# Routing tokens to experts: list operands made in quarters, one of two products on GpSimd

## The chip, the cores and the metric

The kernel runs on one core of a Trainium2 chip. The metric is the device time of one execution, in microseconds (us). TensorE is written PE in profiles, its weight loads PEld, VectorE DVE, ScalarE ACT, GpSimd POOL, SyncE SP.

## The reference

Sixteen samples of 36 image patches and 128 text tokens, width 192, pass one attention block and then one mixture-of-experts block. What the change touches is the routing of the second:

```python
v = jnp.clip(x @ v_w + v_b, -V_MAX, V_MAX)          # feeds a recurrence along the tokens
logits = x @ gate_w + gate_b                        # 8 experts
probs = jax.nn.softmax(logits, axis=-1)
topv, topi = jax.lax.top_k(probs, K)                # K = 2
topv = topv / jnp.sum(topv, axis=-1, keepdims=True)
comb = jnp.sum(topv[..., None] * jax.nn.one_hot(topi, E, dtype=x.dtype), axis=2)
h = jax.nn.gelu(jnp.einsum('bnd,edf->bnef', x, w1) + b1)
y = jnp.einsum('bnef,efd->bned', h, w2) + b2
ffn_out = jnp.einsum('bne,bned->bnd', comb, y)
```

The kernel computes only the two chosen experts of each token.

## The kernel before, in words

Tokens lie 128 to a slot, in 24 slots (`SLOTS`; three for each of eight pairs of samples); each token has two choices, so there are 48 columns of choices. Sorted by expert and padded, the choices fill 48 tiles (`TILES`) of 128 rows. The kernel has one hand-written instruction order for each engine; semaphores tie them together.

**Around the change, VectorE** (lines 1443 to 1548) works as follows. It takes the last logits from PSUM (L1380) and finds the best two experts (`best`, L1386, L1389). Then, in order: `vtok` and `vsel` (L1449 to L1457, the clipped `v` laid out for the recurrence, signals `v_ready`); the difference of the two logits (L1459, `gap_ready`; ScalarE answers with its exponential, `ratio_ready`); casts of the indices (L1461); two constants in bf16 (L1462, L1463); the one-hot choices (L1465, L1469, `choices_ready`). TensorE answers with two matmuls that count, for each choice, how many of the same expert come before it (L1042, L1044, `ranks_psum`). From these VectorE works out the position of every choice (L1481 to L1512): `lohi_f`, the row within a tile and the tile times 128.

**The list operands.** `where` (L1516, 128 x 2304, 2304 = 48 choices x 48 tiles) marks the tile of each choice; `carry` holds, side by side, `where` times the token's number plus one (`code`, L1519) and `where` times the gate weight (`wk`, L1520); after both VectorE signals `carry_ready`. `pick` (L1525, four instructions of 128 x 1536, `CUTS` = 4, each signals `pick_ready`) marks the row within the tile. TensorE multiplies `pick` by `carry` for the 48 choices and adds up in bank 6 (L1066, 48 matmuls that the profile shows as 96; `lists_psum`). The sum is, for each row of each tile, the token's number plus one and its weight. `where` and `pick` lie in the buffer `rows`, over x2, whose last use is its store to DRAM (L327 on SP, `x2_stored0`, `x2_stored1`); `carry` lies in `vx`. L1528 to L1533 work out the expert of each tile (`eid_ready`).

**Lists.** VectorE copies bank 6 to `lists` (L1536), marks unused rows (L1538), forms `from_row` in float (L1539), then `to_row` (L1541) and the integer `from_row` (L1542, `lists_ready`). GpSimd waits for this and gathers the rows of the first four tiles with indirect DMAs (L421). For each tile TensorE transposes the gathered rows (L1077, L1078), VectorE copies them (L1678, L1680), TensorE does the first layer (L1085, L1089), ScalarE the activation (L696), TensorE the second layer (L1111), VectorE and ScalarE bias and weight (L1715, L714), and GpSimd adds the rows to `planes` in DRAM by `to_row` (L434). ScalarE copies each tile's first-layer weights ahead of time (L684), after `eid_ready`. VectorE does the recurrence of `v` beside the tiles (`beside`).

**TensorE's order before** is: rank matmuls; the twelve small matmuls of the recurrence's input (L1053, L1055, wait for `v_ready`, signal `v_psum`); 24 idle matmuls of 384 columns (`keep_clock(bank[3], 24)`, shown as 48 at L735), which do nothing but keep the engine at work; the wait for `carry_ready`; the list matmuls; the expert tiles. GpSimd, before the gathers, has had nothing to do since its last product (L410).

```python
pe.wait_ge(s["carry_ready"], 1)
for n in range(2 * SLOTS):
    if n % per == 0:
        pe.wait_ge(s["pick_ready"], n // per + 1)
```

Of the kernel before, what the change touches and what calls it, by code (L numbers as in the profile page):

```python
# [5 lines left out]
B, CH, IMG, PATCH = 16, 3, 96, 16  # L6
# [11 lines left out]
NE, FF = 8, 768  # L18
# [7 lines left out]
SLOTS = 3 * PAIRS  # L26
# [60 lines left out]
def early_fusion_block(nc, a, out):  # L87
# [10 lines left out]
    with ctx:  # L98
# [272 lines left out]
        def _(pool):  # L371
# [43 lines left out]
            for w in range(2):  # L415
                pool.wait_ge(s[f"x2_stored{w}"], 8 * PAIRS)
            pool.wait_ge(s["plane_cleared"], 16)
            pool.wait_ge(s["lists_ready"], 1)

            def gather_rows(t):  # L420
                pool.indirect_dma_start(out=xg[:, t % AHEAD, :], out_offset=None, in_=x2_rows,  # L421
                                        in_offset=bass.IndirectOffsetOnAxis(ap=from_row[:, t:t + 1].bitcast(U32),
                                                                            axis=0)).then_inc(s[f"xg_in{t % AHEAD}"], 16)
# [3 lines left out]
            for t in range(TILES):  # L427
                if t + AHEAD < TILES:
                    pool.wait_ge(s["xgT_psum"], 1 + t + 1)
                    gather_rows(t + AHEAD)  # L430
                pool.wait_ge(s["y2_ready"], 2 + t + 1)
                if t:
                    pool.wait_ge(s[f"plane_written{(t - 1) % 4}"], 16 * ((t - 1) // 4 + 1))
                pool.indirect_dma_start(out=planes,  # L434
                                        out_offset=bass.IndirectOffsetOnAxis(ap=to_row[:, t:t + 1].bitcast(U32), axis=0),
                                        in_=y2[:, t % 4, :], in_offset=None, compute_op=ALU.add).then_inc(s[f"plane_written{t % 4}"], 16)
# [293 lines left out]
        def _(pe):  # L730
# [316 lines left out]

            pe.wait_ge(s["v_ready"], 1)
# [10 lines left out]

            keep_clock(bank[3], 24)  # L1060
            per = 2 * SLOTS // CUTS
            pe.wait_ge(s["carry_ready"], 1)
            for n in range(2 * SLOTS):
                if n % per == 0:
                    pe.wait_ge(s["pick_ready"], n // per + 1)
                last = nc.tensor.matmul(bank[6][:, 0:2 * TILES], pick[:, n, :], carry[:, n].rearrange("p c t -> p (c t)"),  # L1066
                                        start=n == 0, stop=n == 2 * SLOTS - 1)
            last.then_inc(s["lists_psum"], 1)
# [51 lines left out]
        def _(dve):  # L1120
# [319 lines left out]
            ch.done(V.memset(vsel[:, :, :], 0.0))  # L1440
            ch.sync()
# [7 lines left out]
            ch.done(V.tensor_scalar(vtok[:, :], lg[:, :, NE], -3.0, 3.0, ALU.max, ALU.min))  # L1449
            ch.sync()  # L1450
            vt = vtok[:, :].rearrange("p (i k) -> p i k", k=3)
            for half in range(2):
                at = B * half
                V.tensor_copy(vsel[:, 2 * half, at:at + B].rearrange("p (i b) -> p i b", b=2), vt[:, :, 0:2])
                for b in range(2):
                    last = V.tensor_copy(vsel[64 * b:64 * b + 64, 2 * half + 1, at:at + B].rearrange("p (i b) -> p i b", b=2)[:, :, b],
                                         vt[64 * b:64 * b + 64, :, 2])  # L1457
            last.then_inc(s["v_ready"], 1)
# [3 lines left out]
            V.tensor_copy(beforeb[:, :], C("before"))  # L1462
            ch.done(V.memset(onesb[:, :], 1.0))  # L1463
# [50 lines left out]
            for w in range(2):  # L1514
                dve.wait_ge(s[f"x2_stored{w}"], 8 * PAIRS)
            ch.done(V.tensor_tensor(where[:, :, :], lohi_f[:, 1, :].unsqueeze(2).to_broadcast([128, 2 * SLOTS, TILES]),  # L1516
                                    C("steps").unsqueeze(1).to_broadcast([128, 2 * SLOTS, TILES]), ALU.is_equal))
            ch.sync()
            V.tensor_tensor(carry[:, :, 0, :], where[:, :, :], C("code").unsqueeze(2).to_broadcast([128, 2 * SLOTS, TILES]), ALU.mult)  # L1519
            V.tensor_tensor(carry[:, :, 1, :], where[:, :, :],  # L1520
                            wk[:, :, :].rearrange("p k s -> p (k s)").unsqueeze(2).to_broadcast([128, 2 * SLOTS, TILES]),
                            ALU.mult).then_inc(s["carry_ready"], 1)
            per = 2 * SLOTS // CUTS
            for n in range(CUTS):
                V.tensor_tensor(pick[:, per * n:per * (n + 1), :], lohi_f[:, 0, per * n:per * (n + 1)].unsqueeze(2).to_broadcast([128, per, 128]),  # L1525
                                C("iota128").unsqueeze(1).to_broadcast([128, per, 128]), ALU.is_equal).then_inc(s["pick_ready"], 1)
# [7 lines left out]

            dve.wait_ge(s["lists_psum"], 1)
            ch.done(V.tensor_copy(lists[:, 0:2, :], bank[6][:, 0:2 * TILES].rearrange("p (c t) -> p c t", c=2)))  # L1536
            ch.sync()
            ch.done(V.scalar_tensor_tensor(lists[:, 2, :], lists[:, 0, :], 0.0, C("away"), ALU.is_equal, ALU.mult))  # L1538
            ch.done(V.tensor_scalar(lists[:, 3, :], lists[:, 0, :], -1.0, 0.0, ALU.add, ALU.max))  # L1539
            ch.sync()  # L1540
            ch.done(V.scalar_tensor_tensor(to_row[:, :], lists[:, 0, :], -1.0, lists[:, 2, :], ALU.add, ALU.add))  # L1541
            V.tensor_copy(from_row[:, :], lists[:, 3, :]).then_inc(s["lists_ready"], 1)  # L1542
# [309 lines left out]
```

## Time and profile before

| | us |
|---|---|
| median of three runs | 612.64 |
| lowest and highest | 610.85, 613.18 |
| the profiled execution | 612.09 |
| its span | 610.3 |
| PE, DVE, ACT, POOL busy | 534.5, 365.0, 295.0, 171.1 |
| mean granted clock of TensorE | 0.962 of full |

The profiled execution's time is 1.8 us longer than its span, for what lies around the instructions. Times in views count from the start of the span. A row of a timeline shows start and duration; rows of one engine can overlap by about 0.1 us, since the next instruction is taken in while the last one drains. Merged rows (x4) run from the first start to the last end.

### The profile page before, as it was taken

The page shows a single profiled execution, that of the slowest core. Times are in us where ns is not written, and L with a number is a line of the kernel's source. Part 1 is how long each engine was busy: PE and PEld are TensorE (multiplying, and loading weights), DVE is VectorE, ACT ScalarE, POOL GpSimd, SP SyncE. Part 2 cuts the span into 40 slices and gives each one's busy share as a digit, 9 for nine tenths or more (in the row PEclk, how much of TensorE's full clock was granted, in tenths as well). Part 3 has the DMA queues.
Part 4 walks back from the last instruction along what each step waited for, and adds up shares of the span by engine and source line. Part 5 has one row for each costly group of instructions (what it writes and reads, how often), then busy time and mean ns, then how long its engine had stood idle before and what let it go on. Part 6 is the DMA issues. An engine that isn't in the chain of part 4 may idle for free.

```text
span 610.3 us, 12307 instructions
## 1 busy us (share of the span) xinstructions
PE 534.5 (88%) x4076; PEld 438.5 (72%) x4077; DVE 365.0 (60%) x1090; ACT 295.0 (48%) x718; POOL 171.1 (28%) x133
## 2 busy tenths in 40 slices
PE   0999996898988889999997969999999999999940
PEld 0987993454545667777664659999999999999940
DVE  3397796675746787777567933545575345445423
ACT  0002313556666455555431025766767766766710
POOL 0003850111201000000000031655555655555530
PEclk9997997999999999999998988999999999999985
DMA  8755000000000000000297011233224232233229
GB/s 228 274 233 181 1 1 0 1 1 1 1 2 1 1 2 22 20 21 22 71 403 278 0 27 21 39 45 46 39 41 52 41 45 45 39 44 47 34 26 287
DMA packets 28131, 40.95 MB, mean 67 GB/s; under 512 B 5990, under 2 KB 25740, under 8 KB 27528
## 3 DMA queue, kind: packets, MB, share of 16 engines
q1 hardware_dynamic: 15484, 28.15, 13.0%
q0 software_dynamic: 9216, 9.44, 10.6%
q10 hardware_dynamic: 3390, 2.85, 1.6%
q8 instruction: 21, 0.34, 0.2%
q14 instruction: 20, 0.16, 0.1%
HBM read 28.55 MB, written 11.87 MB: 66 GB/s over the span
## 4 chain that ended last, share of the span: by engine, by line
PE 67%; DVE 15%; DMA 5%; issue 4%; ACT 4%; ACTq 1%; POOL 1%; SPq 0%; DVEq 0%; POOLq 0%
PE bank L1111 15%; PE scores_ps L1085 5%; PE bank L1085 5%; PE bank L735 5%; PE scores_ps L1089 3%; PE bank L1089 3%; PE bank L821 3%; PE bank L760 2%; PE scores_ps L899 2%; DMA planes<-place_a,place_c 2%; DVE arena L1311 2%; PE bank L959 2%; PE bank L1066 2%; DVE rows L1168 2%; PE scores_ps L735 2%
## 5 line engine op out<-in xcount | busy, mean ns | idle before, releaser
L1111 PE MATMUL bank<-arena,vx 128*128 x576 | 106.2, 334 | 0.0
L434 POOL DMA_INDIRECT planes<-place_a,place_c x48 | 77.9, 1622 | 92.7 <-ACT place_a L714 80.0
L1111 PEld LDWEIGHTS bank<-arena,vx 128*128 128x128 f32 x576 | 92.3, 190 | 5.7
L684 ACT ACTIVATE arena<-arena 128x1158 f32 x48 | 56.0, 1169 | 62.6 <-ACT vx L696 36.6
L421 POOL DMA_INDIRECT rows<-x_rows,place_c x48 | 47.6, 992 | 100.2 <-DVE place_c L1542 85.9
L1715 DVE TENSOR_TENSOR place_a<-bank,place_a 128x192 f32<-128x192 f32 x48 | 17.2, 358 | 78.8 <-PE bank L1111 64.5
L696 ACT ACTIVATE vx<-scores_ps,arena 128x128 f32<-128x128 f32 x144 | 39.8, 376 | 24.0 <-PE scores_ps L1089 23.8
L696 ACT ACTIVATE vx<-bank,arena 128x128 f32<-128x128 f32 x144 | 39.8, 375 | 14.2 <-PE bank L1089 14.2
L735 PE MATMUL bank<-cst,ones 128*128 128x384 f32 x116 | 41.8, 500 | 0.0
L1311 DVE TENSOR_TENSOR arena<-scores_ps,cst 128x876 f32<-128x876 f32 x32 | 34.1, 1067 | 6.7 <-PE scores_ps L902 6.3
L1085 PE MATMUL scores_ps<-vx,arena 128*128 128x128 f32 x288 | 37.3, 281 | 0.0
L1085 PE MATMUL bank<-vx,arena 128*128 128x128 f32 x288 | 36.1, 275 | 0.0
L1085 PEld LDWEIGHTS scores_ps<-vx,arena 128*128 128x128 f32 x288 | 35.3, 198 | 0.0
L821 PE MATMUL bank<-place_c,arena 128*128 128x320 f32 (+1 forms) x96 | 32.1, 491 | 3.2 <-DVE arena L1269 3.2
L410 POOL TENSOR_TENSOR rows<-vx,place_a 128x360 f32<-128x360 f32 x8 | 6.4, 801 | 100.7 <-PE bank L926 81.9
L1085 PEld LDWEIGHTS bank<-vx,arena 128*128 128x128 f32 x288 | 34.2, 192 | 0.0
L1338 DVE RECIPROCAL arena<-arena 64x164 f32<-64x164 f32 x16 | 18.7, 1170 | 24.9 <-ACT arena L598 24.9
L380 POOL TENSOR_TENSOR rows<-rows,cst 108x1152 f32<-108x1152 f32 x8 | 17.2, 2165 | 57.9 <-ACT rows L452 57.9
L452 ACT ACTIVATE rows<-arena 108x1152 f32<-108x1152 f32 x8 | 9.2, 1162 | 48.8 <-DMA arena<-in_xwin_dram 29.4
L403 POOL TENSOR_TENSOR h<-h,attn_bias 128x576 f32<-128x576 f32 x8 | 12.4, 1556 | 63.1 <-DVE arena L1234 63.1
L899 PE MATMUL scores_ps<-rows,arena 32*128 32x256 f32 x192 | 22.6, 423 | 8.5 <-ACT arena L580 6.3
L735 PEld LDWEIGHTS bank<-cst,ones 128*128 128x128 f32 x116 | 21.1, 193 | 11.9 <-issue 1.3
(299 smaller groups left out, 1140.1 us busy)
## 6 DMA issues: line engine op xcount, KB each, us to landing
arena<-in_w_dram SPq DMA_DIRECT2D x1, 4632.0 KB, 22.0
arena<-in_w_dram SPq DMA_DIRECT2D x1, 4608.0 KB, 15.0
arena<-in_xwin_dram SPq DMA_DIRECT2D x1, 3888.0 KB
arena<-in_wpatch_dram SPq DMA_DIRECT2D x5, 729.0 KB
planes<-zero SPq DMA_DIRECT2D x1, 2688.0 KB, 9.9
x_rows<-rows SPq DMA_DIRECT2D x8, 288.0 KB, 3.3
arena<-planes SPq DMA_DIRECT2D x4, 576.0 KB, 6.3
cst<-in_consts_dram SPq DMA_DIRECT2D x1, 1045.5 KB, 6.2
```

Of the source, the lines that this page charges most:

```text
L421: pool.indirect_dma_start(out=xg[:, t % AHEAD, :], out_offset=None, in_=x2_rows, in_offset=bass.IndirectOffsetOnAxis(ap=from_row[:, t:t + ...
L434: pool.indirect_dma_start(out=planes, out_offset=bass.IndirectOffsetOnAxis(ap=to_row[:, t:t + 1].bitcast(U32), axis=0), in_=y2[:, t % 4, : ...
L684: A.activation(w1s[:, w, :], w1[:, ds(e * W1C, W1C)], ACT.Copy).then_inc(s["w1_copied"], 1)
L696: ins = A.activation(hT[:, w, 128 * c:128 * (c + 1)], bank[1 + 2 * w + c % 2][:, 128 * (c // 2):128 * (c // 2 + 1)], ACT.Gelu_apprx_tanh, ...
L735: nc.tensor.matmul(at[:, 0:384], ones[:, :], cst[:, 0:384], start=True, stop=True)
L821: ins = nc.tensor.matmul(bank[4 + n % 2][:, 0:TW], lhsT, wtok[at, f, :], start=late is None, stop=late is not None)
L899: nc.tensor.matmul(bank[r][:, 0:2 * NT], qk[at, 2 + c, q * L + NI:(q + 1) * L], qm[at, w, c, b].rearrange("p k n -> p (k n)"), start=True, ...
L1085: nc.tensor.matmul(bank[1 + 2 * w + c % 2][:, 128 * (c // 2):128 * (c // 2 + 1)], w1s[:, w, 128 * c:128 * (c + 1)], xgT[:, w, 0:128], star ...
L1089: last = nc.tensor.matmul(bank[1 + 2 * w + c % 2][:, 128 * (c // 2):128 * (c // 2 + 1)], w1s[lo:lo + 64, w, col:col + 128], xgT[lo:lo + 64 ...
L1111: last = nc.tensor.matmul(bank[5 + w][:, 0:D], hT[:, w, 128 * c:128 * (c + 1)], w2[:, c, ds(e0 * D, D)], start=c == 0, stop=c == FC - 1)
L1311: V.tensor_tensor(S[:, n % 2, :, 0:wide], scores_ps[:, :].rearrange("p (r n) -> p r n", r=STRIPS)[:, :, 0:wide], C("mask").unsqueeze(1).to ...
L1338: V.reciprocal(scale[0:32 * GRP], dev).then_inc(s["scale_ready"], 1)
```

## The change

- VectorE: the two bf16 constants go ahead of the last logits; `vtok` and `vsel` go from ahead of the routing to behind `eid_ready`. The lines between are moved as they are.
- `where`, `carry` column 0 and `pick` are made in four quarters, one after another, each of `where` signalling `where_ready`, each of `pick` `pick_ready`. `carry` column 1 is made by GpSimd, a quarter after each `where_ready`, signalling `weights_placed`. `carry_ready` is gone.
- TensorE: the lists come straight behind the rank matmuls and 14 idle matmuls; each quarter waits for `pick_ready` and `weights_placed`. The recurrence's matmuls follow, then 4 idle ones.
- `from_row` comes straight from bank 6 and signals `lists_ready` alone; `to_row` follows and signals `targets_ready`, for which GpSimd waits ahead of the first scatter.

```diff
@@ -414,6 +414,14 @@
 
             for w in range(2):
                 pool.wait_ge(s[f"x2_stored{w}"], 8 * PAIRS)
+            per = 2 * SLOTS // CUTS
+            weight = wk[:, :, :].rearrange("p k s -> p (k s)")
+            for n in range(CUTS):
+                at = slice(per * n, per * (n + 1))
+                pool.wait_ge(s["where_ready"], n + 1)
+                P.tensor_tensor(carry[:, at, 1, :], where[:, at, :], weight[:, at].unsqueeze(2).to_broadcast([128, per, TILES]),
+                                ALU.mult).then_inc(s["weights_placed"], 1)
+
             pool.wait_ge(s["plane_cleared"], 16)
             pool.wait_ge(s["lists_ready"], 1)
 
@@ -428,6 +436,8 @@
                 if t + AHEAD < TILES:
                     pool.wait_ge(s["xgT_psum"], 1 + t + 1)
                     gather_rows(t + AHEAD)
+                if t == 0:
+                    pool.wait_ge(s["targets_ready"], 1)
                 pool.wait_ge(s["y2_ready"], 2 + t + 1)
                 if t:
                     pool.wait_ge(s[f"plane_written{(t - 1) % 4}"], 16 * ((t - 1) // 4 + 1))
@@ -1045,6 +1055,16 @@
                              start=True, stop=True).then_inc(s["ranks_psum"], 1)
 
 
+            keep_clock(bank[3], 14)
+            per = 2 * SLOTS // CUTS
+            for n in range(2 * SLOTS):
+                if n % per == 0:
+                    pe.wait_ge(s["pick_ready"], n // per + 1)
+                    pe.wait_ge(s["weights_placed"], n // per + 1)
+                last = nc.tensor.matmul(bank[6][:, 0:2 * TILES], pick[:, n, :], carry[:, n].rearrange("p c t -> p (c t)"),
+                                        start=n == 0, stop=n == 2 * SLOTS - 1)
+            last.then_inc(s["lists_psum"], 1)
+
             pe.wait_ge(s["v_ready"], 1)
             for half in range(2):
                 step = 1 - 2 * half
@@ -1056,16 +1076,7 @@
                                             C("ident")[:, 64 * b:64 * b + NI][:, ::step], start=False,
                                             stop=half == 1 and b == 1, skip_group_check=True)
             last.then_inc(s["v_psum"], 1)
-
-            keep_clock(bank[3], 24)
-            per = 2 * SLOTS // CUTS
-            pe.wait_ge(s["carry_ready"], 1)
-            for n in range(2 * SLOTS):
-                if n % per == 0:
-                    pe.wait_ge(s["pick_ready"], n // per + 1)
-                last = nc.tensor.matmul(bank[6][:, 0:2 * TILES], pick[:, n, :], carry[:, n].rearrange("p c t -> p (c t)"),
-                                        start=n == 0, stop=n == 2 * SLOTS - 1)
-            last.then_inc(s["lists_psum"], 1)
+            keep_clock(bank[3], 4)
 
             pe.sem_inc(s["l1_psum"], 2)
             pe.sem_inc(s["xgT_psum"], 1)
@@ -1438,6 +1449,8 @@
             take_logits(LATE + 1)
             token_scales(PAIRS - 1)
             ch.done(V.memset(vsel[:, :, :], 0.0))
+            ch.done(V.tensor_copy(beforeb[:, :], C("before")))
+            ch.done(V.memset(onesb[:, :], 1.0))
             ch.sync()
             take_logits(LATE + 2)
             dve.wait_ge(s["logit_taken"], LATE + 2)
@@ -1446,6 +1459,78 @@
                 take_logits(g)
             dve.wait_ge(s["logit_taken"], 2 * PAIRS)
             best(3 * (PAIRS - 2), SLOTS)
+            V.tensor_tensor(wk[:, 0, :], m8[:, :, 1], m8[:, :, 0], ALU.subtract).then_inc(s["gap_ready"], 1)
+            for k in range(2):
+                ch.done(V.tensor_copy(ixf[:, k, :], ix[:, :, k]))
+            ch.sync()
+            ch.done(V.tensor_tensor(ohf[:, :, :], ixf[:, :, :].rearrange("p k s -> p (k s)").unsqueeze(2).to_broadcast([128, 2 * SLOTS, NE]),
+                                    C("iota8").unsqueeze(1).to_broadcast([128, 2 * SLOTS, NE]), ALU.is_equal))
+            ch.sync()
+            for k in range(2):
...
+            last.then_inc(s["choices_ready"], 1)
+
+            dve.wait_ge(s["ratio_ready"], 1)
...
+            ch.done(V.tensor_copy(lohi_f[:, :, :], lohi[:, :, :]))
+            ch.sync()
+            for w in range(2):
+                dve.wait_ge(s[f"x2_stored{w}"], 8 * PAIRS)
+            per = 2 * SLOTS // CUTS
+            for n in range(CUTS):
+                at = slice(per * n, per * (n + 1))
+                V.tensor_tensor(where[:, at, :], lohi_f[:, 1, at].unsqueeze(2).to_broadcast([128, per, TILES]),
+                                C("steps").unsqueeze(1).to_broadcast([128, per, TILES]), ALU.is_equal).then_inc(s["where_ready"], 1)
+                dve.wait_ge(s["where_ready"], n + 1)
+                V.tensor_tensor(carry[:, at, 0, :], where[:, at, :], C("code")[:, at].unsqueeze(2).to_broadcast([128, per, TILES]), ALU.mult)
+                V.tensor_tensor(pick[:, at, :], lohi_f[:, 0, at].unsqueeze(2).to_broadcast([128, per, 128]),
+                                C("iota128").unsqueeze(1).to_broadcast([128, per, 128]), ALU.is_equal).then_inc(s["pick_ready"], 1)
+
+            ch.done(V.tensor_tensor(ecmp[:, :, :], cnt[0:1, 1, :].unsqueeze(1).to_broadcast([1, TILES + 2, NE]),
+                                    C("tile8", 1).rearrange("p (t e) -> p t e", e=NE), ALU.is_le))
+            ch.sync()
+            ch.done(V.tensor_reduce(eidf[:, :], ecmp[:, :, :], AX.X, ALU.add))
+            ch.sync()
+            V.tensor_scalar(eid[:, :], eidf[:, :], NE - 1.0, None, ALU.min).then_inc(s["eid_ready"], 1)
+
             ch.done(V.tensor_scalar(vtok[:, :], lg[:, :, NE], -3.0, 3.0, ALU.max, ALU.min))
             ch.sync()
@@ -1456,90 +1541,14 @@
                     last = V.tensor_copy(vsel[64 * b:64 * b + 64, 2 * half + 1, at:at + B].rearrange("p (i b) -> p i b", b=2)[:, :, b],
                                          vt[64 * b:64 * b + 64, :, 2])
             last.then_inc(s["v_ready"], 1)
-            V.tensor_tensor(wk[:, 0, :], m8[:, :, 1], m8[:, :, 0], ALU.subtract).then_inc(s["gap_ready"], 1)
-            for k in range(2):
-                ch.done(V.tensor_copy(ixf[:, k, :], ix[:, :, k]))
-            V.tensor_copy(beforeb[:, :], C("before"))
-            ch.done(V.memset(onesb[:, :], 1.0))
...
-            ch.done(V.tensor_copy(lohi_f[:, :, :], lohi[:, :, :]))
-            ch.sync()
-            for w in range(2):
-                dve.wait_ge(s[f"x2_stored{w}"], 8 * PAIRS)
-            ch.done(V.tensor_tensor(where[:, :, :], lohi_f[:, 1, :].unsqueeze(2).to_broadcast([128, 2 * SLOTS, TILES]),
-                                    C("steps").unsqueeze(1).to_broadcast([128, 2 * SLOTS, TILES]), ALU.is_equal))
-            ch.sync()
-            V.tensor_tensor(carry[:, :, 0, :], where[:, :, :], C("code").unsqueeze(2).to_broadcast([128, 2 * SLOTS, TILES]), ALU.mult)
-            V.tensor_tensor(carry[:, :, 1, :], where[:, :, :],
-                            wk[:, :, :].rearrange("p k s -> p (k s)").unsqueeze(2).to_broadcast([128, 2 * SLOTS, TILES]),
-                            ALU.mult).then_inc(s["carry_ready"], 1)
-            per = 2 * SLOTS // CUTS
-            for n in range(CUTS):
-                V.tensor_tensor(pick[:, per * n:per * (n + 1), :], lohi_f[:, 0, per * n:per * (n + 1)].unsqueeze(2).to_broadcast([128, per, 128]),
-                                C("iota128").unsqueeze(1).to_broadcast([128, per, 128]), ALU.is_equal).then_inc(s["pick_ready"], 1)
-
...
-            V.tensor_scalar(eid[:, :], eidf[:, :], NE - 1.0, None, ALU.min).then_inc(s["eid_ready"], 1)
 
             dve.wait_ge(s["lists_psum"], 1)
+            V.tensor_scalar(from_row[:, :], bank[6][:, 0:TILES], -1.0, 0.0, ALU.add, ALU.max).then_inc(s["lists_ready"], 1)
             ch.done(V.tensor_copy(lists[:, 0:2, :], bank[6][:, 0:2 * TILES].rearrange("p (c t) -> p c t", c=2)))
             ch.sync()
             ch.done(V.scalar_tensor_tensor(lists[:, 2, :], lists[:, 0, :], 0.0, C("away"), ALU.is_equal, ALU.mult))
-            ch.done(V.tensor_scalar(lists[:, 3, :], lists[:, 0, :], -1.0, 0.0, ALU.add, ALU.max))
-            ch.sync()
-            ch.done(V.scalar_tensor_tensor(to_row[:, :], lists[:, 0, :], -1.0, lists[:, 2, :], ALU.add, ALU.add))
-            V.tensor_copy(from_row[:, :], lists[:, 3, :]).then_inc(s["lists_ready"], 1)
+            ch.sync()
+            V.scalar_tensor_tensor(to_row[:, :], lists[:, 0, :], -1.0, lists[:, 2, :], ALU.add, ALU.add).then_inc(s["targets_ready"], 1)
 
```

## Rows read from the trace of the kernel before

**Rows 1.** The page's chain of work that ended last, by engine.

```profile
PE 67%; DVE 15%; DMA 5%; issue 4%; ACT 4%; ACTq 1%; POOL 1%; SPq 0%; DVEq 0%; POOLq 0%
```

**Rows 2.** Busy time by stretch: us, PE, PEld, DVE, ACT, POOL, PEclk, DMA, GB/s.

```profile
380.00:400.00 20.00, 20.00 (x172) 18.70 (x171) 11.93 (x61) 13.66 (x36) 10.87 (x9) 1.00 0.29 45
```

**Rows 3.** The chain that ended last, in order of time: start us, us, what.

```profile
331.09 16.26 PE bank L735 x48
347.35 10.71 PE bank L1066 x96
...
359.93 2.79 DMA rows<-x_rows,place_c
...
362.86 0.38 PE scores_ps L1077
...
365.27 2.56 PE scores_ps L1085 x12
367.83 1.58 PE scores_ps L1089 x12
...
374.54 1.34 PE scores_ps L1085 x12
375.88 0.87 PE scores_ps L1089 x12
```

**Rows 4.** Timeline, 325 to 359 us: start us, us, engine, line, operation [idle before].

```profile
325.72 0.18 DVE L1449 TENSOR_SCALAR vtok<-arena 128x24 f32<-128x24 f32 x1
...
326.82 0.20 DVE L1459 TENSOR_TENSOR wk<-arena 128x24 f32<-128x24 f32 x1
326.94 0.26 DVE L1461 CAST ixf<-arena 128x24 f32<-128x24 uint32 x2
...
327.51 0.56 DVE L1465 TENSOR_TENSOR place_b<-ixf,cst 128x384 f32<-128x384 f32 x1
...
328.79 0.50 PE L1042 MATMUL bank<-ohb,beforeb 128*128 128x384 bf16 x1 [3.42 <-DVE ohb L1469]
...
336.79 2.56 DVE L1516 TENSOR_TENSOR rows<-place_b,cst 128x2304 f32<-128x2304 f32 x1
...
344.32 6.76 DVE L1525 TENSOR_TENSOR rows<-place_b,cst 128x1536 f32<-128x1536 f32 x4
...
352.18 0.18 DVE L1533 TENSOR_SCALAR eid<-eidf 1x50 int32<-1x50 f32 x1
353.32 2.23 ACT L684 ACTIVATE arena<-arena 128x1158 f32 x2 [26.04 <-DVE eid L1533]
...
358.84 0.18 DVE L1542 CAST place_c<-lists 128x48 int32<-128x48 f32 x1
```

**Rows 5.** Busy time by stretch, around two falls and one rise of PEclk.

```profile
328.00:329.00 1.00, 0.21 (x1) 0.13 (x2) 0.93 (x5) 0.00 (x0) 0.00 (x0) 0.91 0.84 296
332.00:333.00 1.00, 1.00 (x5) 0.54 (x4) 0.90 (x4) 0.00 (x0) 0.00 (x0) 0.89 0.07 25
362.00:363.00 1.00, 0.14 (x1) 0.17 (x2) 0.00 (x0) 0.00 (x0) 0.69 (x2) 0.97 0.07 25
```

**Rows 6.** The stores of x2: the line's issues, and the last one's landing (last column).

```profile
L327 SPq DMA_DIRECT2D x_rows<-rows x8: 359/360/426, 229.9 to 316.1; - x8
...
x_rows<-rows SPq DMA_DIRECT2D x1, 288.0 KB, 17.8
```

**Rows 7.** Timeline, 107 to 110 us: GpSimd and VectorE on SBUF operands at once.

```profile
107.30 1.41 POOL L403 TENSOR_TENSOR h<-h,attn_bias 128x576 f32<-128x576 f32 x1 [5.68 <-DVE arena L1234]
107.39 1.69 DVE L1278 SCALAR_TENSOR_TENSOR arena<-arena 128x328 f32<-128x328 f32 x1 [0.16 <-ACT arena L518]
...
109.19 0.48 DVE L1278 SCALAR_TENSOR_TENSOR arena<-arena 128x328 f32<-128x328 f32 x1
```

**Rows 8.** GpSimd's two-input forms with a broadcast: ns min/median/max, first and last start.

```profile
L410 POOL TENSOR_TENSOR rows<-vx,place_a x8: 797/800/810, 185.8 to 273.3; 128x360 f32<-128x360 f32 x8
...
L380 POOL TENSOR_TENSOR rows<-rows,cst x8: 2103/2112/2543, 46.8 to 74.2; 108x1152 f32<-108x1152 f32 x8
```

More of the change, by code:

```diff
@@ L1448, in _ @@
             best(3 * (PAIRS - 2), SLOTS)
-            ch.done(V.tensor_scalar(vtok[:, :], lg[:, :, NE], -3.0, 3.0, ALU.max, ALU.min))
-            ch.sync()
[L1451 to L1458, printed above, removed]
             V.tensor_tensor(wk[:, 0, :], m8[:, :, 1], m8[:, :, 0], ALU.subtract).then_inc(s["gap_ready"], 1)
@@ L1533, in _ @@
             V.tensor_scalar(eid[:, :], eidf[:, :], NE - 1.0, None, ALU.min).then_inc(s["eid_ready"], 1)
+            ch.done(V.tensor_scalar(vtok[:, :], lg[:, :, NE], -3.0, 3.0, ALU.max, ALU.min))
+            ch.sync()
+            vt = vtok[:, :].rearrange("p (i k) -> p i k", k=3)
+            for half in range(2):
+                at = B * half
+                V.tensor_copy(vsel[:, 2 * half, at:at + B].rearrange("p (i b) -> p i b", b=2), vt[:, :, 0:2])
+                for b in range(2):
+                    last = V.tensor_copy(vsel[64 * b:64 * b + 64, 2 * half + 1, at:at + B].rearrange("p (i b) -> p i b", b=2)[:, :, b],
+                                         vt[64 * b:64 * b + 64, :, 2])
+            last.then_inc(s["v_ready"], 1)
             dve.wait_ge(s["lists_psum"], 1)
+            V.tensor_scalar(from_row[:, :], bank[6][:, 0:TILES], -1.0, 0.0, ALU.add, ALU.max).then_inc(s["lists_ready"], 1)
             ch.done(V.tensor_copy(lists[:, 0:2, :], bank[6][:, 0:2 * TILES].rearrange("p (c t) -> p c t", c=2)))
```

## The prediction

> **What bounds the kernel now.** I read the page first. Its summary of the chain of work that ended last gives TensorE 67% and VectorE 15% [rows 1]: in most stretches TensorE sets the pace, in some VectorE does. Then I read the busy time by stretch. In the expert loop, 380 to 400 us, TensorE is busy for all 20.00 us [rows 2]; so whatever the change gains or loses ahead of that loop comes out of, or is added to, the end, unshortened. Last I read the chain in order of time around the edit, and VectorE's own timeline beside it. The chain calls 331.09 to 347.35 TensorE's (the idle matmuls that hold the clock), then the list matmuls for 10.71 us to 358.06 [rows 3]. That is only half true. Beside it VectorE works almost without a pause from 325.72 to 351.08 [rows 4], and the list matmuls wait for it: they need `carry_ready`, at 344.4, and a quarter of `pick`. So the stage is 11 us of VectorE making operands that nobody reads yet, followed by matmuls, then 0.96 us of list arithmetic, a gather whose first rows let a transpose start at 362.86, and two first-layer parts at a low clock.
>
> **Part 1: `vtok` and `vsel` go behind the lists, two constants ahead of the logits.** On the path to `choices_ready` this removes 326.82 - 325.72 = 1.10 us, and of the 0.31 us between the last cast (ends 327.20) and L1465 (327.51) all but the usual 0.03 of a wait: 0.28 [rows 4]. The two constants cost nothing where they now stand, since VectorE waits there for TensorE's logits. The two rank matmuls then start near 327.4 and no longer at 328.8; the clock was still whole at 327.4 (it falls late in the microsecond 328 to 329, mean 0.91) [rows 5]. Full speed would halve them; I take 0.25 us, with ends 0 and 0.3. Together 1.63 us: the first `where` starts at 336.79 - 1.63 = 335.16.
>
> **A wait that could appear.** `where` and the GpSimd products overwrite x2, so both wait for the last store of x2. It was issued at 316.1 and took 17.8 us [rows 6], landing at 333.9. That is 1.3 us before 335.16: no cost, but a cover thinner than the 2.9 us of before.
>
> **Part 2: quarters.** VectorE prices: 384 elements take 0.56 us (L1465), 2304 take 2.56 (L1516), hence 1.04 ns an element and 0.16 fixed; a quarter of `where` (576) is 0.76, with its wait 0.79. The quarter of `carry` column 0 follows it, fixed part mostly hidden: 0.67. A quarter of `pick` is 1.67 (6.76 us for four) [rows 4]. Sum 3.13 us a quarter, 12.6 us with the last drain: left alone, the last `pick` is ready at 347.8, against 351.1 before. The list matmuls take 10.71 / 4 = 2.68 us a quarter [rows 3], less than 3.13, so only the last quarter lies behind VectorE.
>
> **Part 3: GpSimd makes `carry` column 1.** The third full pass of VectorE (2.5 us) is gone, and this is included above. What is new is what it does to VectorE. The rows show it: while GpSimd ran a two-input operation from 107.30 for 1.41 us, the VectorE operation on two SBUF inputs that started at 107.39 took 1.69 us; the next one of the same shape took 0.48 [rows 7]. So 1.21 us were lost, all of GpSimd's time but 0.20: the two engines did not share, one stood still. Every operation of the new loop (`where`, `carry`, `pick`) has two SBUF inputs. The Trainium skill (GPSIMD Engine Reference, Key points) says that GpSimd shares its SBUF interfaces with VectorE and contends with VectorE instructions with two SBUF inputs; by that rule, which the trace bears out, a product made beside VectorE is a product in VectorE's time. Price of one product of 128x576 with a weight broadcast along the row: the two nearest forms with such a broadcast are 360 elements in 0.80 and 1152 in 2.11 us [rows 8], so 1.65 ns an element and 1.16 us for 576, of which 0.96 holds VectorE: I take 1.0, four times 4.0 us. The upper end is the 1.41 us of the same element count without that broadcast, 1.21 each, 4.8 in all; the lower is 0, if the handovers fall into gaps. I take 4.0 because the broadcast forms are the nearest. The skill's price (same page, Elementwise, side-by-side cycle accounting: 4497 ns for 2048 elements) would be an estimated 1.4 us for 576, and by it the end would come 1 us later. Who goes first at a handover hardly matters: VectorE's and GpSimd's times add up either way. So a quarter takes 4.13 us and the last `pick` or product ends at 351.8; plus 2.68 and 0.1 the lists are complete at 354.55, against 358.06: **3.5 us earlier** (part 1's 1.63 included).
>
> **Part 4: row numbers straight from the bank.** Before, `lists_ready` came at 359.02, 0.96 us after the last list matmul [rows 3, 4]. Now one operation stands between, about 0.24 us: **0.72 us**. `to_row` is made behind it and waited for by GpSimd only before the first scatter (the scatter's rows and order stay as they were); that scatter still waits for the first y2, ten microseconds later. What is queued behind GpSimd's new wait is just that scatter.
>
> **What moves behind.** `eid_ready` comes at about 351.8 + 1.36 = 353.1, before 352.36 [rows 4]. ScalarE's two weight copies follow it by 1 us and take 2.23 [rows 4]: done at 356.4, well before the first layer. `v_ready` follows at 354.25, and TensorE asks for it at 354.55: level, not late. No queue of SP is passed and no DMA is moved; the four gathers merely start earlier.
>
> **Part 5: the clock at the first tiles.** Before, TensorE sat idle for 4.8 us ahead of the first transpose, and the clock fell at 363 (mean 0.97 in 362 to 363) [rows 5]. The first tile's layer then took 2.56 + 1.58 us against 1.34 + 0.87 two tiles on [rows 3]: 1.93 lost, and I estimate 0.7 more on the transposes around it, from the 0.38 of the first. Now, behind the lists, the recurrence's matmuls (before, 1.5 of the 2.3 us from 328.79, where the rank matmuls begin, to 331.09, nearly all at half clock [rows 3, 4, 5]; about 0.9 at full) and eight idle ones at 16.26 / 48 = 0.34 us [rows 3] last from 354.55 to 358.1; the gather's rows allow the first transpose at 362.86 - 3.5 - 0.72 = 358.64. So the cover ends 0.5 us before it is needed, and the clock should hold: **2.6 us**, ends 0 and 2.9.
>
> **Sum.** 3.5 + 0.72 + 2.6 = 6.8 us. The profiled execution took 612.09 us (span 610.3), so 605.3. The median of the three runs, 612.64, lies 0.55 above the profiled one, within their own spread (610.85 to 613.18).
>
> **Rivals.**
> - **No hold-up.** If GpSimd's short rows fit between VectorE's reads, the 4.0 us come back: 601.3. The row at 107.39 speaks against it; for it is only that `where` and weight are broadcast patterns.
> - **Low clock at the end of the lists.** TensorE now waits up to 2 us before the first quarter and 4.13 - 2.68 = 1.4 us before each other. Idle stretches of 3.4 us (until 328.79) and 4.8 us (358.06 to 362.86) brought the clock down before [rows 3, 4, 5]; broken work of this kind isn't in the trace. If it is low when the lists end, the 2.6 are not gained, and cover of 1.5 + 8 x 0.68 = 6.9 us ends at 361.5, 2.8 us after the rows are there: 605.3 + 2.6 + 2.8 = 610.7.
> - **The slower side: the lists wholly at 1.2 GHz.** They then take 21.4 us from about 339.3, until 360.7, and with 6.9 us of cover behind, the first transpose comes at 367.6, 4.7 us later than before, at the same low clock: 616.8. It loses once the lists end later than about 356. Against it: at half speed a quarter is 5.4 us of matmuls in a pitch of 4.13, so the gaps close, and unbroken work from 328.8 brought the clock back by 333 [rows 5].
> - **The change doesn't do what it says.** "Beside" may be untrue wholly, with products slower than any form here; each 0.25 us in a product's hold costs 1.0. At 1.21 each the time is 606.1; only at 2.7 each is the whole gain gone.
>
> **How the numbers follow.** The forecast with its bounds (604.5 to 606.5) has 0.62; no hold-up 0.13; low clock at the end 0.13; the slower side 0.04; 0.08 lies between these. A measurement of this kernel can tell about 0.5% (3.1 us) from no change, so faster means below 609.0. Faster: 0.62 + 0.13 + 0.05 = 0.80; same 0.13 + 0.02 = 0.15; slower 0.05. The range runs from the no-hold-up case with its tolerance, 600.8, to 609.5, which leaves out most of the low-clock and all of the slower case.
>
> **What would show it.** In the changed profile: first `where` near 335.2; products of 1.1 to 1.4 us on GpSimd and, beside each, one VectorE operation longer by about 1.0; four `pick` quarters 4.1 apart, not 3.1; the last list matmul near 354.6; the first gather 0.9 us after it and a bit; granted clock 1.00 throughout 340 to 370 and the first tile's layer at 1.34 + 0.87. I am wrong if `pick` comes at a pitch of 3.1 (no hold-up), if TensorE waits for products and not for `pick`, or if the clock row shows 0.5 behind the lists.

## The result, and the profile after

| | us |
|---|---|
| before, median of 18 | 612.58 (610.56 to 613.66) |
| changed, median of 18 | 607.39 (604.26 to 611.30) |
| ratio | 0.9927, 95% interval 0.9907 to 0.9946 |
| changed, the profiled execution | 606.95, span 605.1 |

Faster by 4.5 us by the ratio and 5.2 by the medians, against 6.8 forecast for one execution. The changed kernel's times are spread over 7.0 us here, those of before over 3.1. Measured once more beside each other (e9 below), the two kernels are 7.3 us apart by the medians, with intervals that touch only between 0.9907 and 0.9910. The two intervals together run from 3.3 to 9.6 us, so the steps of the sum are read from the profiles.

The chain of work that ended last of the changed kernel, in order of time (start us, us, what):

```profile
325.59 0.18 DVE arena L1391
...
336.65 0.77 DVE rows L1520
337.44 0.76 DVE vx L1523
338.20 2.62 DVE rows L1524
340.82 0.68 DVE rows L1520
...
350.46 2.64 DVE rows L1524
353.10 0.04 issue
353.14 2.93 PE bank L1064 x24
356.10 0.22 DVE place_c L1546
356.36 0.83 issue
357.19 3.03 DMA rows<-x_rows,place_c
360.22 0.14 issue
360.35 0.30 PE scores_ps L1088
...
362.33 1.34 PE scores_ps L1096 x12
363.67 0.87 PE scores_ps L1100 x12
```

The idle matmuls and 10.71 us of list matmuls, which made up this part of the chain before [rows 3], are gone from it; VectorE's operands are the chain, with one quarter of list matmuls (x24) behind them. In this execution everything up to the last copy of logits came later: L1391 here starts at 325.59, the same copy (L1380) before at 324.02; of the change, only the two constants lie ahead of that copy. In the ten profiles of this document it starts between 322.6 and 325.6 us. So I count from that copy. The last row of the table holds the first two tiles' transposes and first layers.

| us from the last copy of logits to | before | changed | gained in the step | forecast |
|---|---|---|---|---|
| first `where` | 12.77 | 11.06 | 1.71 | 1.63 |
| end of the list matmuls | 34.02 | 30.47 | 1.84 (3.55 in all) | 3.5 in all |
| first transpose | 38.84 | 34.76 | 0.53 | 0.72 |
| first second-layer matmul | 48.08 | 41.46 | 2.54 | 2.6 |
| sum | | | 6.62 | 6.8 |

Behind the first second-layer matmul 238.2 us remain to the end of the span before, and 238.1 in the changed kernel: what was gained ahead of it arrives unshortened, and the 5.2 us between the two spans are these 6.62, less the 1.57 by which this execution reached the copy later, plus 0.15 of the rest.

Timeline of the changed kernel, one quarter (L1520 `where`, L1523 `carry` column 0, L422 the GpSimd product, L1524 `pick`, L1064 list matmuls of the quarter before):

```profile
340.75 0.75 DVE L1520 TENSOR_TENSOR rows<-place_b,cst 128x576 f32<-128x576 f32 x1
...
340.88 2.92 PE L1064 MATMUL bank<-vx,rows 128*128 128x96 f32 x24 [0.67 <-DVE rows L1524]
341.53 0.76 DVE L1523 TENSOR_TENSOR vx<-rows,cst 128x576 f32<-128x576 f32 x1
341.57 1.72 POOL L422 TENSOR_TENSOR vx<-rows,wk 128x576 f32<-128x576 f32 x1 [2.37 <-DVE rows L1520]
342.21 2.71 DVE L1524 TENSOR_TENSOR rows<-place_b,cst 128x1536 f32<-128x1536 f32 x1
344.84 0.74 DVE L1520 TENSOR_TENSOR rows<-place_b,cst 128x576 f32<-128x576 f32 x1
...
344.97 2.92 PE L1064 MATMUL bank<-vx,rows 128*128 128x96 f32 x24 [1.17 <-DVE rows L1524]
```

`where` starts 4.09 us apart. `pick` takes 2.71 us where four in a row had 1.67 each, 1.76 with their drain [rows 4]: 0.95 us lost. The row of GpSimd's product begins 0.04 us after `carry` column 0 and ends at 343.29, and `carry` ended at 342.29. Durations are all that the profile shows, and they fit one order: the product waits for `carry`, does its work in the 1.00 us after it, and `pick`, whose row has already begun, stands meanwhile. TensorE waits 1.17 us in front of each later quarter.

### The profile page after: what moved, and what is told of

It reads as the page before. It is cut to its first block, busy times and chain, and to the rows that moved or that the text cites. A ratio compares the mean times of both kernels' runs of the same rounds, so it can differ in the third digit from the quotient of the medians.

```text
span 605.1 us, 12295 instructions
## 1 busy us (share of the span) xinstructions
PE 529.6 (88%) x4064; PEld 434.5 (72%) x4065; DVE 367.5 (61%) x1094; ACT 294.9 (49%) x718; POOL 179.2 (30%) x137
## 4 chain that ended last, share of the span: by engine, by line
PE 61%; DVE 21%; DMA 5%; issue 5%; ACT 4%; ACTq 1%; POOL 1%; SPq 0%; DVEq 0%; POOLq 0%
PE bank L1122 16%; PE scores_ps L1096 5%; PE bank L1096 5%; PE bank L1100 3%; PE scores_ps L1100 3%; PE bank L831 3%; PE scores_ps L909 2%; DMA planes<-place_a,place_c 2%; DVE arena L1322 2%; PE bank L745 2%; PE bank L969 2%; DVE rows L1179 2%; DVE rows L1524 2%; PE bank L770 2%; DMA arena<-planes 1%
## 5 line engine op out<-in xcount | busy, mean ns | idle before, releaser
L745 PE MATMUL bank<-cst,ones 128*128 128x384 f32 x104 | 39.2, 514 | 0.0
L380 POOL TENSOR_TENSOR rows<-rows,cst 108x1152 f32<-108x1152 f32 x8 | 18.5, 2325 | 59.2 <-ACT rows L462 59.2
L1096 PEld LDWEIGHTS scores_ps<-vx,arena 128*128 128x128 f32 x288 | 34.0, 192 | 0.0
L1689 DVE COPY vx<-scores_ps 64x128 f32<-64x128 f32 x96 | 28.2, 294 | 1.3
```

Of the source, the lines that this page charges most:

```text
L745: nc.tensor.matmul(at[:, 0:384], ones[:, :], cst[:, 0:384], start=True, stop=True)
L1096: nc.tensor.matmul(bank[1 + 2 * w + c % 2][:, 128 * (c // 2):128 * (c // 2 + 1)], w1s[:, w, 128 * c:128 * (c + 1)], xgT[:, w, 0:128], star ...
L1689: last = V.tensor_copy(xgT[lo:lo + 64, j % 2, 128:256], bank[0][64:128, 128:256])
```

## The experiments

Medians of 6 to 10 executions, each beside the kernel before (e1 to e4 in one set, with 612.21 us for before; e6 to e9 in another, with 612.57; the changed kernel's first row comes from the set of the result). In these two sets the kernel before spreads over 6.7 and 5.8 us (610.17 to 616.88, 610.50 to 616.31), about as widely as the variants, so the scatter is not the change's alone. Since the times of one kernel spread over 3 to 8 us, verdicts on steps of a microsecond rest on the profiles, counted from the last copy of logits:

| us from the last copy of logits to | end of lists | first transpose | second layer | median | ratio to before, interval |
|---|---|---|---|---|---|
| changed (first profile) | 30.47 | 34.76 | 41.46 | 607.39 | 0.9927 (0.9907 to 0.9946) |
| e9, the same again | 30.48 | 34.79 | 41.59 | 605.27 | 0.9877 (0.9844 to 0.9910) |
| e1, products on VectorE | 29.34 | 33.62 | 41.90 | 606.47 | 0.9889 (0.9851 to 0.9926) |
| e2, products on ScalarE | 27.38 | 31.63 | 39.99 | 603.73 | 0.9848 (0.9808 to 0.9887) |
| e3, no idle matmuls behind | 30.48 | 34.72 | 44.22 | 609.27 | 0.9937 (0.9904 to 0.9971) |
| e4, more of them | 30.49 | 34.79 | 41.48 | 606.25 | 0.9911 (0.9881 to 0.9940) |
| e6, `vtok` first | 31.81 | 36.13 | 44.37 | 608.19 | 0.9918 (0.9888 to 0.9948) |
| e7, rows by way of `lists` | 30.48 | 35.23 | 41.92 | 606.55 | 0.9900 (0.9869 to 0.9931) |
| e8, ScalarE and more idle matmuls | 27.11 | 31.33 | 38.02 | 603.04 | 0.9836 (0.9806 to 0.9865) |

**Theory:** GpSimd's product stops VectorE for as long as it works, so moving it there costs more than it takes away; the gain comes from the quarters, the reordering and the kept clock. **Rival:** GpSimd's help is real, and `pick` is longer for a reason of its own.

### e1: the products back on VectorE, still in quarters

```diff
-                pool.wait_ge(s["where_ready"], n + 1)
-                P.tensor_tensor(carry[:, at, 1, :], where[:, at, :], weight[:, at]...
...
                 V.tensor_tensor(carry[:, at, 0, :], where[:, at, :], C("code")...
+                V.tensor_tensor(carry[:, at, 1, :], where[:, at, :], weight[:, at]...
```

> The gate-weight products go back to VectorE, still in quarters; GpSimd makes none. If the two engines exclude each other on SBUF operands (one product lengthens a VectorE pick from 1.67 to 2.63 us in the changed kernel), VectorE alone does a quarter in 0.79 + 0.67 + 0.67 + 1.67 = 3.80 us against 4.09 measured: last list matmul and end 1.2 us earlier than the changed kernel. If GpSimd's help is real and the longer pick has another cause (its own reads, or the wait), pick stays near 2.6 and a quarter takes 4.8: 2.6 us later.

Timeline of e1, one quarter (L1517 is the product, L1519 `pick`):

```profile
340.34 0.75 DVE L1513 TENSOR_TENSOR rows<-place_b,cst 128x576 f32<-128x576 f32 x1
341.13 0.76 DVE L1516 TENSOR_TENSOR vx<-rows,cst 128x576 f32<-128x576 f32 x1
341.80 0.75 DVE L1517 TENSOR_TENSOR vx<-rows,wk 128x576 f32<-128x576 f32 x1
342.47 1.75 DVE L1519 TENSOR_TENSOR rows<-place_b,cst 128x1536 f32<-128x1536 f32 x1
344.14 0.75 DVE L1513 TENSOR_TENSOR rows<-place_b,cst 128x576 f32<-128x576 f32 x1
```

The pitch is 3.80 us as forecast by the theory, and `pick` is 1.75 us again. The lists end 1.13 us sooner than in the changed kernel. The rival is out: taking the help away makes the stage faster. The product costs VectorE 0.67 us when it makes it, and 0.95 when GpSimd does. At the end of this profile the gain is not seen, since the clock fell (below). The median is 0.9 us below the changed kernel's first one and 1.2 above its second, so the time alone decides nothing. e1 also gives the price of the quarters by themselves: its lists end 34.02 - 29.34 = 4.68 us earlier than before, 1.71 of them by part 1, so the quarters with all products on VectorE are worth 2.97 us, and GpSimd's products take 1.13 of that away.

### e2: the products on ScalarE

```diff
+                act.wait_ge(s["where_ready"], n + 1)
+                for m in range(per * n, per * (n + 1)):
+                    last = A.activation(carry[:, m, 1, :], where[:, m, :], ACT.Copy, scale=weight[:, m:m + 1])
+                last.then_inc(s["weights_placed"], 1)
```

> The gate-weight products go to ScalarE, twelve 128x48 copies with a scale per partition for each quarter. If the hold-up is GpSimd's, pick is 1.67 us again, a quarter takes 3.13 to 3.2, and the end comes 3.7 us before the changed kernel (less up to 0.5 if ScalarE's last twelve end after the last pick). If any second engine reading the same rows slows VectorE, pick stays above 2.2 and the gain is under 1.5 us.

Timelines of e2, one quarter, VectorE and then ScalarE:

```profile
337.92 0.76 DVE L1519 TENSOR_TENSOR rows<-place_b,cst 128x576 f32<-128x576 f32 x1
338.71 0.76 DVE L1522 TENSOR_TENSOR vx<-rows,cst 128x576 f32<-128x576 f32 x1
339.39 1.75 DVE L1523 TENSOR_TENSOR rows<-place_b,cst 128x1536 f32<-128x1536 f32 x1
341.06 0.75 DVE L1519 TENSOR_TENSOR rows<-place_b,cst 128x576 f32<-128x576 f32 x1
```

```profile
338.71 2.81 ACT L682 ACTIVATE vx<-rows,wk 128x48 f32<-128x48 f32 x12 [0.32 <-DVE rows L1519]
341.84 2.81 ACT L682 ACTIVATE vx<-rows,wk 128x48 f32<-128x48 f32 x12 [0.32 <-DVE rows L1519]
```

ScalarE reads the same rows of `where` at the same time, and `pick` keeps its 1.75 us: the pitch is 3.14. ScalarE needs 2.81 us for what GpSimd does in 1.0, but VectorE doesn't wait for it; TensorE does, by 0.4 us behind the first and the last `pick`. The lists end 3.09 us sooner than in the changed kernel, not 3.7: ScalarE's last twelve end 0.4 us behind the last `pick`, and the clock fell while the lists ran (e8, where it didn't, ends them another 0.27 us sooner). With e1 this settles the cause of the longer `pick`: it is GpSimd beside VectorE, not any second engine on these rows.

### e3: no idle matmuls behind the recurrence's

```diff
             last.then_inc(s["v_psum"], 1)
-            keep_clock(bank[3], 4)
```

> The four idle matmuls behind the recurrence's matmuls are left out. If the 2.5 us of the first tiles come from the clock, TensorE now idles 3.5 us ahead of the first transpose, the granted clock falls to 0.5 in most executions, the first layer takes 2.56 + 1.58 again, and the end is 1.5 to 2.6 us later than the changed kernel. If the first tiles are faster for another reason, nothing moves.

The chain of e3, from the first transpose, and the busy time by stretch (us, then busy PE, PEld, DVE, ACT, POOL; the third number from the end is the granted clock):

```profile
357.40 0.30 PE scores_ps L1087
...
359.63 2.56 PE scores_ps L1095 x12
362.19 1.58 PE scores_ps L1099 x12
```

```profile
353.00:358.00 5.00, 1.39 (x16) 0.97 (x15) 1.91 (x10) 2.94 (x3) 3.10 (x3) 1.00 0.13 35
358.00:359.00 1.00, 0.03 (x1) 0.06 (x1) 0.80 (x3) 0.00 (x0) 0.69 (x2) 0.61 0.30 66
359.00:362.00 3.00, 3.00 (x14) 2.90 (x14) 0.88 (x3) 0.00 (x0) 1.37 (x2) 0.50 0.31 78
```

The clock falls in 358 to 359 and the first layer takes the 2.56 and 1.58 us of before [rows 3]. The lists end where they did; the second layer begins 2.76 us later. The mechanism of part 5 is shown, with its size: 2.5 to 2.8 us. The time moves the same way, by 1.9 us against the changed kernel's first median, with intervals that overlap.

### e4 and e9: where the scatter comes from

e4 has this edit; e9 is the changed kernel itself, without one.

```diff
-            keep_clock(bank[3], 4)
+            keep_clock(bank[3], 5)
...
             token_transpose(0, 0, 1, first=True)
+            keep_clock(bank[3], 1)
             token_transpose(1, 1, 1)
```

> One idle pair more behind the recurrence's matmuls (5 for 4) and one pair between the first and the second transpose. Theory: the changed kernel's executions lie between 604.3 and 611.3 us (those before between 610.6 and 613.7) because in some of them the clock still falls in the 2.5 us around the first transposes; then the upper ones come down, the median by 1 to 1.5 us. Rival: the scatter arises elsewhere (at the lists, or in the first 100 us); then nothing moves, or the 0.3 us of added matmuls show.

> The changed kernel itself beside the others, on their chip: 605 to 609 us, quarters 4.09 us apart. Another profile of it shows whether the clock falls elsewhere than in the first one (at the lists or at the first transposes), which is how the scatter of its times would come about.

The two expectations are partly answered. The median of e4 is 606.25 us (604.84 to 610.00). That is 1.1 us under the changed kernel's first median, as expected, but 1.0 over e9's 605.27 (604.37 to 607.82), and two of its ten are still above 609: the times don't show a gain by e4. The premise of that expectation, that the kernel before scatters less, didn't hold either (6.7 us in the same set). The profiles show where the clock falls. Busy time by stretch of e9, the changed kernel itself, at the lists:

```profile
332.00:335.00 3.00, 3.00 (x11) 1.77 (x10) 2.79 (x8) 0.00 (x0) 0.00 (x0) 1.00 0.04 12
...
336.00:342.00 6.00, 3.63 (x16) 3.08 (x15) 5.97 (x5) 0.00 (x0) 2.97 (x2) 0.73 0.00 0
343.00:350.00 7.00, 7.00 (x54) 7.00 (x54) 6.93 (x6) 0.00 (x0) 3.45 (x2) 0.82 0.00 0
350.00:365.00 15.00, 12.29 (x100) 9.95 (x100) 8.40 (x37) 5.17 (x9) 5.17 (x5) 1.00 0.14 34
```

and the list matmuls on TensorE's timeline, with the wait ahead of them (three quarters run together, x72):

```profile
338.92 11.43 PE L1064 MATMUL bank<-vx,rows 128*128 128x96 f32 x72 [2.37 <-DVE rows L1524]
```

Here the 14 idle matmuls ran at full clock, so they were over 2.37 us before the first quarter was ready; the clock fell as the list matmuls began, and these ran at half of it until it came back. TensorE is then busy for all of 343 to 350, works the delay off by the last quarter, and the lists end at 30.48 us, as in the first profile (30.47), where the clock had been low earlier, the idle matmuls had lasted longer, and the wait was 0.67. At this pitch of 4.09 us a fall at the lists costs nothing. A fall at the first transposes does. Chain and busy time of e1 there:

```profile
361.25 2.56 PE scores_ps L1088 x12
363.81 1.04 PE scores_ps L1092 x12
```

```profile
335.00:357.00 22.00, 18.95 (x129) 15.38 (x128) 20.46 (x41) 2.92 (x3) 1.04 (x1) 1.00 0.00 0
...
358.00:361.00 3.00, 1.16 (x6) 0.59 (x5) 0.88 (x3) 0.00 (x0) 2.39 (x3) 0.95 0.32 86
361.00:362.00 1.00, 1.00 (x7) 1.00 (x6) 0.68 (x3) 0.00 (x0) 0.70 (x2) 0.50 0.27 75
```

TensorE is busy for only 1.16 of those 3 us, since its eight idle matmuls end at 358.4, and the clock falls within the last of the three. From the first transpose to the second layer takes 8.28 us here, 8.36 in e2, 8.24 in e6; in the changed kernel's two profiles, e4, e7 and e8 it takes 6.69 to 6.80. So of six profiles with the changed kernel's cover (changed, e9, e1, e2, e6, e7), three lost 1.5 to 1.7 us, but neither of the two of the changed kernel itself. What decides it stays open. It isn't the length of the wait ahead of the first transpose: that was 0.67 to 0.73 us in the three that lost the clock, 0.70 and 0.71 in the changed kernel's two, and 1.16 in e7, which kept it.

A fall there can be one source of the scatter. Another is older: the last copy of logits itself starts 2.9 us apart in these profiles, for nearly the same instructions. In executions without a profile only the mean granted clock is known. Of the eighteen of the result, the six at 0.964 or 0.965 took 606.8 to 611.3 us and the six at 0.970 took 604.3 to 607.4; e9's six show no such order (the one at 0.969 took 607.82, the longest). Which part of the scatter is whose stays open.

### e6 and e7: two parts undone

```diff
             best(3 * (PAIRS - 2), SLOTS)
+            ch.done(V.tensor_scalar(vtok[:, :], lg[:, :, NE], -3.0, 3.0, ALU.max, ALU.min))
...
```

> vtok and vsel go back ahead of the routing; the two constants stay where the change put them. Theory: they are on the path to the choices and nothing hides them, so from the last logits to the first where takes 1.10 us more, and the end comes 1.1 us later than the changed kernel. Rival: the wait for the ranks or the clock hides part of it, and under 0.5 us shows.

The first transpose comes 1.37 us later than in the changed kernel (36.13 against 34.76), 1.1 expected; VectorE's copy of the rank matmuls' result starts 0.82 us after the choices, against 0.60 in the changed kernel, so the 0.25 us of part 1 for the rank matmuls at full clock went as well. The step is real and unhidden.

```diff
-            V.tensor_scalar(from_row[:, :], bank[6][:, 0:TILES], -1.0, 0.0, ALU.add, ALU.max).then_inc(s["lists_ready"], 1)
...
+            V.tensor_copy(from_row[:, :], lists[:, 3, :]).then_inc(s["lists_ready"], 1)
```

> from_row again comes out of lists in four steps ahead of lists_ready. Theory: 0.72 us from the last list matmul to the first transpose come back (3.5 rather than 4.3 us in the changed kernel, so 5.0), and the end is 0.7 later. Rival: the gather's start is held by something else (GpSimd's 0.9 us ahead of the first transfer), and nothing moves.

The chain of e7 behind the lists:

```profile
354.13 0.27 DVE lists L1546
...
354.98 0.11 DVE place_c L1552
...
355.96 2.75 DMA rows<-x_rows,place_c
```

VectorE's part grows by 0.7 us, but the first transpose comes only 0.44 to 0.47 later (35.23 against 34.79 and 34.76), because the first gathered rows take 2.75 us here, 2.79 before [rows 3], and 3.03 in the changed kernel. Most of that difference lies in GpSimd's own row for the first gather. Timelines of the changed kernel and of e7:

```profile
356.93 0.84 DVE L1555 TENSOR_TENSOR spec<-spec 128x192 f32<-128x192 f32 x3
357.19 1.34 POOL L429 DMA_INDIRECT rows<-x_rows,place_c  x1 [5.72 <-DVE place_c L1546]
```

```profile
355.04 0.84 DVE L1556 TENSOR_TENSOR spec<-spec 128x192 f32<-128x192 f32 x3
355.96 1.15 POOL L429 DMA_INDIRECT rows<-x_rows,place_c  x1 [6.45 <-DVE place_c L1552]
```

Where VectorE's three products of `spec`, each with two SBUF inputs, run beside the start of the first gather, its row takes 1.31 to 1.34 us (eight of the ten profiles). Where they have ended, it takes 1.15 (e7 and the kernel before). That accounts for 0.2 of the 0.24 to 0.28 us, if it is the cause: no run moves these products, so it is not shown.

### e8: ScalarE's products and more idle matmuls

As e2 and e4 together, with `keep_clock(bank[3], 17)` for 14 ahead of the lists.

> Products on ScalarE as before in these runs, with 17 idle matmuls for 14 ahead of the lists, 5 for 4 behind, and one between the first two transposes. Theory: from the last logits to the first second-layer matmul takes 37.9 to 38.3 us in every clock pattern (ScalarE alone, with the clock falling twice: 40.0); the time is 601.5 to 602.5. Rival: the idle matmuls ahead of the lists end too late where the clock is low for their first 3.4 us, and cost up to 1.5 us: nothing gained over ScalarE alone, 603.7.

Busy time by stretch of e8, 40 us around the routing:

```profile
325.00:365.00 40.00, 37.30 (x238) 29.06 (x240) 29.34 (x82) 20.05 (x66) 5.15 (x5) 1.00 0.19 60
```

The clock stays whole through the routing in this one profile, and the second layer begins 38.02 us after the last copy of logits, as expected: 3.44 better than the changed kernel, 1.97 better than e2. The profiled execution took 601.45 us; the median is 603.04 (601.45 to 604.28), 0.5 over the expected 601.5 to 602.5, ratio 0.9836. Behind the second layer's start 238.5 us remain here and 238.7 in e2, about half a microsecond more than in the changed kernel; why stays open. This version is faster than the kernel before, and than the changed kernel in the same set: all six of its executions lie below all six of e9 (604.37 to 607.82), though the intervals of the two ratios overlap by 0.0021. Whether it is better than e2 alone the medians (603.04 and 603.73) don't decide.

## Why the prediction was right

The forecast time was 605.3, with 604.5 to 606.5 as its bounds. The profiled execution (606.95) and the first median (607.39) lie above these bounds and inside the wider range to 609.5; e9's median (605.27) lies inside them. What came out is the mechanism and, counted from the last copy of logits, each step of the sum to within 0.2 us.

**Part 1** (1.63): 1.71 measured, and e6 gives 1.37 for the `vtok` part. **The wait for x2** did not appear. **Part 2 and 3** (a quarter of 4.13, lists 3.5 us earlier): 4.09 and 3.55. The step that carried this was the reading of one pair of rows [rows 7]: a VectorE operation lost 1.21 us beside 1.41 us of GpSimd. The Trainium skill's rule (GPSIMD Engine Reference, Key points) and e1 and e2 agree with it. The price of a product, 1.0 us of VectorE's time out of the two broadcast forms [rows 8], was measured at 0.95. The estimate that the prediction made from the Trainium skill's figure (GPSIMD Engine Reference, Elementwise, side-by-side cycle accounting), 1.4 us for 576 elements, was worked out wrongly: 4497 ns for 2048 elements gives an estimated 1.26 us in proportion, which holds VectorE for 1.06 and puts the end 0.2 us later, not 1 us. The trace shows 1.00 us of work for a product, less than both.

**Part 4** (0.72): VectorE's arithmetic is shorter by that (e7 adds 0.7 us of it back), but 0.53 arrived at the transpose; e7 gives 0.44 to 0.47. The step took the gather's duration as given, and it grew from 2.79 to 3.03 us.

**Part 5** (2.6): 2.54 in the first profile, 2.76 by e3. Here a chance was mis-sized rather than a term. I held the clock to be safe, with cover that ends "0.5 us before it is needed". It ended 0.7 us before, and that was no safe cover: in three of six profiles with the same cover the clock fell at the first transposes. The changed kernel kept it in both of its profiles, and with three of six this may be luck. The rival "low clock at the end of the lists" had a chance of 0.13 and a price of 5.4 us, for a clock already low when the lists end. No profile shows that. What the three show is a later fall, behind the cover, and it costs 1.5 to 1.7 us, since the clock comes back within the first layer and the idle matmuls run at full clock before it. How often it happens in the changed kernel, and whether it took part in the smaller gain of the first set (5.2 us by the medians, 7.3 in the set of e9), no run shows. In the first profile the difference between 6.62 us and the 5.2 of the spans is the later start, not the clock.

**The rivals.** No hold-up: refuted by the rows of `pick` and by e1. Lists wholly at the low clock: they do start at it in e9, e3, e4 and e7, and, as the argument against said, the gaps close. The change not doing what it says: true in the small. GpSimd takes 0.67 us of work off VectorE and takes 0.95 of its time.

## What to carry to other kernels

Before moving an operation on SBUF operands from VectorE to GpSimd, look in the trace for one pair that overlaps: if the VectorE one is longer by nearly the other's duration, set that against what VectorE would need for the operation itself. Here it was 0.95 us against 0.67, so the move was a loss, and ScalarE, even at nearly three times GpSimd's working time, was the better place. A producer's operands cut into quarters, so that the consumer's work falls between them, hides the whole consumer but its last quarter, as long as a quarter of it is shorter than a quarter of the producer (here 2.9 of 10.7 us stayed behind the last operand). Idle matmuls that keep a clock should reach up to the work that needs it: here a cover that ended 0.7 us short lost the clock in three of six profiles, and the two with more of it (e4, e8) kept it. A fall in a stage with slack cost nothing here, a fall in a chain without slack 1.5 to 2.8 us. And a gain of 1% wants more than one set of runs: the same two kernels came out 5.2 and 7.3 us apart.

## What the runs showed of the hardware that I had not expected

- A waiting GpSimd product gets in between two VectorE operations that follow each other without a pause: the row of `pick` begins at 342.21, `carry` ended at 342.29, and still it is `pick` that is 0.95 us longer and the product that ends 1.00 us after `carry` (the order is inferred from these durations).
- Twelve ScalarE copies of 128x48 beside VectorE's operations on the same buffer left these unchanged (1.75 us in e1 and in e2).
- The same 14 idle matmul pairs ended 2.37 us or 0.67 us before the first quarter, depending on whether the clock had fallen while they ran; neither moved the end of the lists by more than 0.01 us.
- The first gather's row on GpSimd took 1.31 to 1.34 us in the eight profiles in which two-input products of VectorE ran beside its start, and 1.15 in the two in which they had ended; that these are the cause is not tested.
